# A graph and mixture kernel on one core: every block of x with its own buffer in the prologue, first gathers ahead of the barrier, a lead of three batches

**Trace summary.** How to read it: one execution, slowest core, us unless ns; L and a number is a source line. 1 busy time by engine, 2 the same in 40 slices (tenths; PEclk the granted TensorE clock), 3 DMA queues, 4 the chain that set the end, 5 groups by cost and what they waited for, 6 DMA issues and landing times.

```text
span 1515.7 us, 29482 instructions
## 1 busy us (share of the span) xinstructions
PE 1399.6 (92%) x8986; PEld 1299.5 (86%) x8986; DVE 1174.9 (78%) x3200; ACT 1087.8 (72%) x2221; POOL 885.9 (58%) x917
## 2 busy tenths in 40 slices
PE   4843589999999999999999999999999999999998
PEld 4842477889899998989899998989899998999997
DVE  6553677888888888888888888888888888766664
ACT  5622466777777877787777877777777777677776
POOL 1007777777777777777777777777777773000000
PEclk9555899999999999999999999999999999999999
DMA  7636777767666777767667767767666775444444
GB/s 239 211 137 182 235 240 221 231 209 234 212 208 221 231 219 222 228 214 231 211 206 223 229 218 225 223 211 229 215 205 220 214 229 167 126 137 129 132 131 133
DMA packets 172850, 308.34 MB, mean 203 GB/s; under 512 B 40890, under 2 KB 73462, under 8 KB 172694
## 3 DMA queue, kind: packets, MB, share of 16 engines
q1 hardware_dynamic: 128774, 176.99, 36.4%
q0 software_dynamic: 43920, 129.43, 28.8%
HBM read 285.68 MB, written 20.64 MB: 202 GB/s over the span
## 4 chain that ended last, share of the span: by engine, by line
PE 72%; DVE 7%; ACT 5%; issue 4%; POOL 3%; DMA 1%; DVEq 0%; ACTq 0%; POOLq 0%
PE bank L836 20%; PE bank L841 10%; PE bank L843 10%; PE bank L842 10%; PE bank L885 6%; PE bank L886 5%; PE bank L887 5%; POOL rows L810 3%; ACT rows L990 1%; PE bank L826 1%; ACT h_f L1007 1%; PE bank L905 1%; DMA rows<-xn_table,step 1%; DVE acc L1249 1%; PE bank L898 1%
## 5 line engine op out<-in xcount | busy, mean ns | idle before, releaser
L810 POOL DMA_INDIRECT rows<-xn_table,step x880 | 876.1, 996 | 278.4 <-issue 264.7
L990 ACT ACTIVATE rows<-rows 128x256 f32<-128x256 f32 x880 | 397.3, 500 | 174.4 <-DVE rows L1129 174.4
L836 PE MATMUL bank<-rows,hot 128*128 128x258 f32 x1760 | 468.5, 391 | 14.1 <-issue 13.5
L1007 ACT ACTIVATE h_f<-bank,bn_c,bn_s 128x384 f32<-128x384 f32 (+1 forms) x544 | 352.9, 649 | 147.4 <-PE bank L843 145.0
L836 PEld LDWEIGHTS bank<-rows,hot 128*128 128x128 f32 x1760 | 329.7, 194 | 54.4 <-issue 23.9
L885 PE MATMUL bank<-wh,h_hi 128*128 128x256 f32 x784 | 243.4, 310 | 4.7 <-issue 4.7
L1227 DVE TENSOR_TENSOR h_lo<-h_f,h_hi 128x384 fp32r<-128x384 f32 (+1 forms) x272 | 147.7, 544 | 123.4 <-ACT h_hi L1016 102.2
L886 PE MATMUL bank<-wh,h_lo 128*128 128x256 f32 x784 | 220.7, 282 | 0.0
L887 PE MATMUL bank<-wl,h_hi 128*128 128x256 f32 x784 | 218.5, 279 | 0.0
L1150 DVE TENSOR_TENSOR acc<-acc,bank 128x258 f32 x440 | 183.9, 418 | 34.7 <-PE bank L836 31.8
L841 PE MATMUL bank<-h_hi,wh 128*128 128x384 f32 (+1 forms) x544 | 200.8, 369 | 1.5 <-ACT h_f L1007 1.2
(11 more groups left out here) (174 smaller groups left out, 1900.9 us busy)
## 6 DMA issues: line engine op xcount, KB each, us to landing
wl<-wl_rows SPq DMA_DIRECT2D x408, 256.0 KB, 3.7
hot_t<-dst_rows SPq DMA_DIRECT2D x110, 256.0 KB, 5.0
rows<-xn_table,step POOLq DMA_INDIRECT x880
xn_table<-xnq POOLq DMA_DIRECT2D x6, 1088.0 KB, 5.7
xnq<-in_x SPq DMA_DIRECT2D x6, 1024.0 KB, 6.9
xt_f<-xn_table SPq DMA_DIRECT2D x15, 384.0 KB
xg<-in_x SPq DMA_DIRECT2D x15, 384.0 KB
out<-acc SPq DMA_DIRECT2D x15, 384.0 KB
```

The costliest lines, as they stand in the source:

```text
L810: pool.indirect_dma_start(out=rows[:, r, s, :], out_offset=None, in_=table_ap, in_offset=bass.IndirectOffsetOnAxis(ap=step[:, r, s:s + 1], ...
L836: mm = M(prod[s % 2][:, 0:MW], hot[:, s, h, :], rows[:, k % RING, s * H + h, 0:MW], start=(h == 0), stop=(h == H - 1))
L990: A(rows[:, r, s, 0:D], rows[:, r, s, 0:D], ACT.Copy, scale=rows[:, r, s, D:D + 1]).then_inc(msg_ready, 1)
L1007: A(h_f[:, m, 0:T], zed[m][:, 0:T], ACT.Relu, bias=bn_c[:, layer, 2 * e + m:2 * e + m + 1], scale=bn_s[:, layer, 2 * e + m:2 * e + m + 1]) ...
```

**Starting point.**

| what | before |
|---|---|
| median time of 3 runs | 1518.86 us (1518.67 to 1520.23) |
| profiled execution: own time | 1517.32 us |
| its span | 1515.7 us |
| busy TensorE matmul / weight load | 1399.6 us (92%) / 1299.5 us (86%) |
| busy VectorE / ScalarE / GpSimd | 1174.9 / 1087.8 / 885.9 us |
| mean of the device memory traffic | 203 GB/s |
| TensorE's granted clock, 46 to 143 us | 0.50 of full speed |
| TensorE's granted clock, 300 to 1500 us | 1.00 of full speed |
| first / last gather issued | 113.5 / 1266.6 us |

**Task.**

```python
def ref(x, src, dst, W_dis, Wr, br, ..., Wo, bo):
    # graph part, on xn = layernorm(x)
    q = xn @ W_dis.T * 0.25                       # 16 scores a node
    E = sum(q[src] * q[dst], axis=-1)             # one number an edge
    aij, rij = relu(E), relu(-E)
    A, R = segment_sum(aij, dst), segment_sum(rij, dst)
    XA = segment_sum(xn[src] * aij[:, None], dst)
    x = x + (XA + xn * R[:, None]) / (A + R + 0.01)[:, None]
    # expert part, on z = layernorm(x): all 8 experts, weighted
    w = softmax(z @ Wr + br)                      # 8 gates a node
    h = relu(bn1(einsum('fd,edh->feh', z, W1)))
    h = relu(bn2(einsum('feh,ehk->fek', h, W2)))
    y = einsum('feh,ehd->fed', h, Wo) + bo
    return x + einsum('fed,fe->fd', y, w)
```

**Change tried.** In the prologue x goes straight into the ring that the gathers use later (four chunks) and into the accumulator's memory (the rest), so no load of x waits for a buffer. The zeroing of the accumulator moves behind the last use of that memory. Sorting the edges' first steps and splitting the 12 weights move from VectorE and ScalarE to GpSimd, and the table's stores from GpSimd's queue to ScalarE's. TensorE begins with the blocks of x, takes the edge work between them, and from the eighth pair on runs two extra matmuls of 512 columns ahead of each pair, apart from four pairs that have the selection beside them. GpSimd issues the gathers of batch 0 before the barrier. The lead has three batches, and the steps of a group's front move one to two steps later in its slots.

```diff
-    LEAD = 6
+    LEAD = 3
-        return LEAD - 2 if g == 0 else LEAD + NE * (g - 1) + 2
+        return LEAD if g == 0 else LEAD + NE * (g - 1) + 4
...
+        rows = sb(top, "rows", [P, RING, SUB, ROW], F32)
+        def gather_batch(pool, k):
+            r = k % RING
+            pool.wait_ge(step_in[r], 16 * (k // RING + 1))
+            for s in range(SUB):
+                pool.indirect_dma_start(out=rows[:, r, s, :], ...).then_inc(gathered[r], 16)
...
             def chunk_of(c):
-                return xnq_t[:] if CHUNK[c] == 1 else xnq[:, c % XB]
+                return rows[:, c] if c < XB else x_end[:, FIRST[c] - XB * LC:...]
...
             def _(sp):
-                    if c >= XB and CHUNK[c] > 1:
-                        sp.wait_ge(table_out[c - XB], 16)
...
+                store_low(0, HW // 2)
                 sp.wait_ge(evac, 1)
...
+                store_low(HW // 2, HW)
...
             def _(pool):
-                for c in range(CH):
-                    pool.wait_ge(q_copied, 2 * (c + 1))
-                    pool.dma_start(table_ap[...], chunk_of(c)).then_inc(table_out[c], 16)
+                pool.wait_ge(edges_in, 96)
+                nc.gpsimd.tensor_copy(dst_f[:], dst_i[:]).then_inc(edges_f, 1)
...
+                for u in range(HW):
+                    nc.gpsimd.tensor_copy(w, raw_a[u]).then_inc(high_a, 1)
+                    nc.gpsimd.tensor_tensor(raw_a[u]..., raw_a[u], w..., ALU.subtract).then_inc(low_a, 1)
                 for c in range(CH):
                     pool.wait_ge(table_out[c], 16)
...
+                pool.wait_ge(q_split, 1)
+                gather_batch(pool, 0)
...
             def _(act):
-                A(acc[:, HW * KC * D:], ..., ACT.Copy, scale=0.0).then_inc(zeroed, 1)
+                def store_table(c):
+                    act.wait_ge(q_copied, c + 1)
+                    act.dma_start(table_ap[...], chunk_of(c)).then_inc(table_out[c], 16)
...
             def _(pe):
+                    if WARM <= u and not SEL <= u < SEL + TC:
+                        for _ in range(2):
+                            nc.tensor.matmul(bank[5 + u % 2][:], src_r[:, 0, 0:P], src_r[:, 0:2, :]..., start=True, stop=True)
...
-                    if u == LC // 2:
-                        selection()
+                    if SEL <= u < SEL + TC:
+                        selection(u - SEL)
...
             def _(dve):
+                V.memset(acc[:, Q_AT:], 0.0)
+                dve.wait_ge(low_out_a, 16 * HW)
+                link(V.memset(acc[:, 0:X_AT], 0.0))
...
-            PER = -(-NW // LEAD)
+            PART = [range(0, 5), range(5, 10), range(10, NW)]
...
-                for k in range(NBATCH):
+                for k in range(1, NBATCH):
...
-                    if k == LEAD - 3:
-                        for stage in range(4):
-                            residual(0, stage)
-                    if k == LEAD - 2:
-                        norm(0)
-                    if k == LEAD - 1:
-                        split_x(0)
-                        softmax_1(0)
-                        softmax_2(0)
-                        split_gates(0)
+                    one_hot_t(k + 2)
+                    if k == LEAD - 1:
+                        for stage in range(4):
+                            residual(0, stage)
+                        norm(0)
+                    weights(k + 1)
+                split_x(0)
+                softmax_1(0)
```

More of the change, by code:

```diff
@@ L63, in graph_mixture @@
     TOK = GB * P
-    LEAD = 6
-    LC = 8
-    CHUNK = [LC] * (NB // LC) + [NB % LC]
+    LEAD = 3
+    LC, XB = 8, 4
+    CHUNK = [LC] * (NB // LC - 1) + [LC // 2, LC // 2, 1]
     CH = len(CHUNK)
+    FIRST = [sum(CHUNK[0:c]) for c in range(CH)]
     assert max(MID, N - MID) <= 1 << 12 and STEPS + NB <= 1 << 12
-    assert STEPS <= 512 and sum(SIZE) == NB and NB % LC == 1 and 0 < ETAIL <= TE
+    assert STEPS <= 512 and sum(SIZE) == NB and sum(CHUNK) == NB and 0 < ETAIL <= TE
     def first_block(g):
@@ L113, in graph_mixture @@
         hot_t = sb(top, "hot_t", [P, 2, SUB * P], BF16)
+        rows = sb(top, "rows", [P, RING, SUB, ROW], F32)
+        assert (RING, SUB) == (XB, LC)
         step_dst = step[:].bitcast(F32)
         step_in, bc_in = [sem(f"step_in{r}") for r in range(RING)], [sem(f"bc_in{u}") for u in range(2)]
+        gathered = [sem(f"gathered{r}") for r in range(RING)]
+        def gather_batch(pool, k):
+            r = k % RING
+            pool.wait_ge(step_in[r], 16 * (k // RING + 1))
+            for s in range(SUB):
+                pool.indirect_dma_start(out=rows[:, r, s, :], out_offset=None, in_=table_ap,
+                                        in_offset=bass.IndirectOffsetOnAxis(ap=step[:, r, s:s + 1], axis=0)).then_inc(gathered[r], 16)
         with ExitStack() as pa:
-            XB = 4
-            xnq = sb(pa, "xnq", [P, XB, LC, ROW], F32)
-            xnq_t = sb(pa, "xnq_t", [P, 1, ROW], F32)
             iota_s = sb(pa, "iota_s", [P, STEPS], F32)
@@ L198, in graph_mixture @@
             raw_in_a = [sem(f"raw_in_a{n}") for n in range(HW)]
-            high_a, low_a, low_out_a = sem("high_a"), sem("low_a"), [sem(f"low_out_a{n}") for n in range(4)]
+            high_a, low_a, low_out_a = sem("high_a"), sem("low_a"), sem("low_out_a")
             raw_a = [acc[:, n * KC * D:(n + 1) * KC * D] for n in range(HW)]
-            low_at = [t[:].rearrange("p c e -> p (c e)")[:, n * KC * D:(n + 1) * KC * D] for t in (src_r, dst_r) for n in range(2)]
+            X_AT = HW * KC * D
+            Q_AT = X_AT + (NB - XB * LC) * ROW
+            x_end = acc[:, X_AT:Q_AT].rearrange("p (b r) -> p b r", r=ROW)
+            q_left = [acc[:, Q_AT + n * NB * Q:Q_AT + (n + 1) * NB * Q].rearrange("p (b q) -> p b q", q=Q) for n in range(2)]
+            assert Q_AT + 2 * NB * Q <= NB * MW
             PAIRS = [(c, i, min(2, CHUNK[c] - i)) for c in range(CH) for i in range(0, CHUNK[c], 2)]
@@ L207, in chunk_of @@
             def chunk_of(c):
-                return xnq_t[:] if CHUNK[c] == 1 else xnq[:, c % XB]
+                return rows[:, c] if c < XB else x_end[:, FIRST[c] - XB * LC:FIRST[c] - XB * LC + CHUNK[c]]
             def edges_of_limits():
@@ L227, in _, with load_x, store_low @@
             def _(sp):
+                def load_x(c):
+                    if CHUNK[c] == 1:
+                        sp.wait_ge(cleared, 3)
+                        sp.dma_start(chunk_of(c)[0:TAIL, 0, 0:D], x[(NB - 1) * P:N, :]).then_inc(x_in[c], 16)
+                    else:
+                        sp.dma_start(chunk_of(c)[:, :, 0:D],
+                                     x[FIRST[c] * P:(FIRST[c] + CHUNK[c]) * P, :].rearrange("(b p) d -> p b d", p=P)).then_inc(x_in[c], 16)
+                def store_low(first, last):
+                    for u in range(first, last):
+                        sp.wait_ge(low_a, u + 1)
+                        sp.dma_start(wl_ap[u % 3 * NE + u // 3], raw_a[u]).then_inc(low_out_a, 16)
+                load_x(0)
+                sp.dma_start(wd_in[:], w_dis).then_inc(wd_here, 16)
                 sp.wait_ge(cleared, 2)
@@ L268, in _ @@
                 sp.dma_start(flat[whole * P:STEPS, :], rows_sb[0:STEPS - whole * P, whole, :]).then_inc(rows_out, 16)
[L269 to L276, removed]
+                sp.wait_ge(step_out, 16)
+                for k in range(RING):
+                    sp.dma_start(step[:, k % RING, :], step_ap[:, k * SW:(k + 1) * SW]).then_inc(step_in[k % RING], 16)
+                sp.wait_ge(rows_out, 32)
                 for k in range(2):
                     sp.dma_start(hot_t[:, k % 2, :], rows_ap[k, :].partition_broadcast(P)).then_inc(bc_in[k % 2], 16)
-                for k in range(RING):
-                    sp.dma_start(step[:, k % RING, :], step_ap[:, k * SW:(k + 1) * SW]).then_inc(step_in[k % RING], 16)
+                store_low(HW // 2, HW)
             @block.gpsimd
@@ L358, in _ @@
                     last.then_inc(xn_ready, 1)
-                    if i == 4:
+                    if i == CHUNK[c] // 4 * 2 and c + 1 < CH:
                         deviations(c + 1)
+                    if scored is not None:
+                        store_table(scored)
+                        scored = None
+                    if i == 2 and c >= 1:
+                        scores(c - 1)
+                        scored = c - 1
                     if u >= 1:
                         turned(u - 1)
[L363 to L372, removed]
                 scores(CH - 2)
                 turned(len(PAIRS) - 1)
+                store_table(CH - 2)
                 scores(CH - 1)
+                store_table(CH - 1)
+                act.wait_ge(bn_var, 1)
+                A(bn_d[:], bn_v[:], ACT.Sqrt).then_inc(bn_sd, 1)
@@ L377, in _ @@
+                for c in range(XB, CH):
+                    act.wait_ge(table_out[c], 16)
+                act.wait_ge(q_split, 2)
```

(198 more changed lines are left out.)

119 lines of the change are left out of this document (52 added, 67 removed).

**Predicted.** GpSimd's gathers and TensorE, running almost level, were taken to bound most of the kernel. From 1519 us, 30 for earlier gathers and 19 for the shorter lead came off, giving 1470 us, range 1448 to 1495.

**Outcome.** Change in run time: -0.77%.

| what | before | after |
|---|---|---|
| median time | 1518.79 us (4 runs) | 1507.26 us (4 runs, 1504.9 to 1510.08) |
| profiled execution: own time / span | 1517.32 / 1515.7 us | 1506.75 / 1504.8 us |
| first gather | 113.5 us | 102.8 us |
| first gather of batch 1 | 124.2 us | 125.6 us |
| last gather | 1266.6 us | 1273.7 us |

The ratio after to before is 0.9923, with a 95% interval of 0.9904 to 0.9941: 11.5 us faster, where 49 us were forecast.

What follows compares the result with a forecast made beforehand.

Steps and rivals of the forecast that it cites:

- The lead: End of the kernel: three batches less of lead remove three slots of 6.2 us without gathers, 19 us.
- The forecast's road to a slower kernel: Prologue and lead: half clock, splits and front squeezed into three batches, paid inside slots at 4.2 us each; 1531 us; slower 0.06.
- The rule that the end follows the gathers' start: Steady part: a shift of the first gather moves everything behind it, until the batches end.
- The start of the gathers: Prologue: about 2 us a pair at ScalarE's pace, first gather at 72 to 78 us, batch 1 effectively 30 us earlier.
- The low-clock branch: Prologue: clock stays at half, added matmuls lengthen pairs, gathers start near 105 us; some 27 us gain remain, 1492 us.

Runs made afterwards that it cites:

- the six kernels with a lead of three: Changed kernel and its edits: small loads earlier, low weight parts stored earlier, both, no added matmuls, batch 0's gathers behind the barrier; 1491.13 to 1513.76 us.

**Why the prediction was wrong.**

- **Main cause.** The forecast was a gain of 49 us, 30 from an earlier start of the gathers and 19 from a shorter lead. The change gained 11.5 us, and all of it comes from the shorter lead. With the lead set back to six alone, the changed kernel took 1528.8 us in place of 1507.3, slower than the kernel before (1518.8). The new prologue gave nothing: the stream of gathers from batch 1 on, which the end follows, began at 125.6 us, against 124.2 us before. The barrier ahead of it opened some 12 us later than before, and taking the gathers of batch 0 out from behind it only made up for that.

- **The lead: right.** The forecast was that three batches less of lead move the end by three slots that have no batch, 19 us. Setting the lead back cost 21.5 us, of which a part is a later start of that kernel's gathers; counted from the start of batch 1, the difference is 1402.3 - 1381.5 = 20.8 us, with 1381.5 us as the mean over the six kernels with a lead of three. In the traces the time behind the last gather went from 249.1 to 231.1 us. The forecast's road to a slower kernel, in which splits and front squeezed into three batches let the slots begin as late as before (1531 us), was not taken: the first expert matmul came at 174.1 us in place of 199.4.

- **The rule that the end follows the gathers' start: right.** Six kernels whose batch 1 began anywhere from 108.7 to 134.0 us ended 1379.8 to 1383.1 us after it. With the gathers of batch 0 put back behind the barrier, the kernel took 1513.8 us, 6.5 us more. It is the start of batch 1 that counts: with the stores alone moved the first gather stayed at 102.45 us, and the kernel still gained 6.1 us.

- **The start of the gathers: wrong, and the step that failed.** The forecast counted about 2 us for a pair of blocks, at ScalarE's pace, which gave the table's last store at 66 us, the first gather at 72 to 78 us and the barrier near 90 us, so that batch 1 would go on as if gathers ran from 83 us, 30 us earlier. That is batch 1 at about 93 us; it came at 125.6. The last store was issued at 92.2 us, the first gather at 102.8 us. In the trace, the 33 us go to four places that a count of engine work per pair doesn't show:
  1. TensorE waited 10.9 us for one semaphore that counts 13 small loads, two of which stand behind 3 MB of weights on the queue.
  2. The clock was expected up, held by the added matmuls. It stayed low until about 72 us, and with the added matmuls a pair took 3.42 us until the selection, in place of the 2 us supposed. Seven such pairs make 10 us.
  3. The first gather was taken to wait for the table. It waited for the sorted steps (the lists of rows that each batch gathers): VectorE came to them at 87.1 us, behind the last chunk's statistics, though the selection that they need had ended at 78.2 us, and needed until 95.3, and the store and the reload took until 102.8. Since the table came only near 95 us, the steps alone account for 8 us at most; putting them earlier was not tried.
  4. The barrier was taken to stand behind the clearing of the accumulator alone. The clearing waited 9.4 us for six stores of weights that are queued behind the sorted steps.

  With the small loads put ahead of the weights and the stores ahead of the sorted steps, and nothing else, the kernel took 1491.1 us (batch 1 at 108.7 us): 16 us of the missing 33 come back by mending the first and the last of these, some 7 of them with a rise of the clock near 63 us in place of 72 to 76. With the stores alone moved the kernel took 1501.2 us, with the small loads alone 1502.6. The other 17 us are argued from the trace and not tried; without the added matmuls the kernel took 1504.7 us, no clear change: the selection began 4.9 us earlier, and the clock rose some 4 us later.

- **The low-clock branch: nearer, but not met.** For a clock that stays low the prediction gave a first gather near 105 us and 1492 us. The clock was low until about 72 us, and the first gather came at 102.8 us. That these agree is in part luck: the branch had neither the 10.9 us wait nor the sorted steps in its sum. Had batch 1 followed at once, ten us later, it would have begun near 113 us; the barrier held it until 125.6. So this branch failed at the barrier, and at the cost told next.

- **A cost that was not foreseen.** From the start of batch 1 the kernel with the change and a lead of six needs 1402.3 us, the kernel before 1393.1 us. So some 9 us of the shorter lead's gain are lost again behind the barrier. In the traces 6.6 us of them lie in the stream of gathers (1149.0 us with the lead of six, 1142.4 before; 1148.1 as changed) and 2.3 us behind the last gather (251.4 us, 249.1 before). The stream falls behind late: batch 58 (of 0 to 109) began 593.4 us after batch 1 in the kernel before, 592.8 with the lead of six and 594.5 as changed; batch 94 began 974.1, 978.2 and 979.6 us after it. So this part is not lost in the lead. GpSimd's gathers took 881.0 us as changed in place of 876.1, and waited 18.5 us for TensorE to free a ring place, against 13.8. What the change alters in these slots is where the steps of a group's front stand; that was not tried alone, so the cause of these 9 us stays open.

The account in profiled executions: +1.4 us (start of batch 1) - 21.2 us (lead, 1402.3 to 1381.1) + 9.2 us (behind the barrier, 1393.1 to 1402.3) = -10.6 us; measured 1506.75 - 1517.32 = -10.57 us. The terms are differences between the same three traces, so the sum has to close and proves nothing more.

**What to carry to other kernels.**

An early first transfer is worth only as much as the barrier behind it lets through: read what each engine waits for last ahead of the barrier, and move that. When one semaphore counts many small loads, and when stores share an in-order queue with work that waits, look at what stands in front of each in the queue's program order. A phase that only fills a pipeline (a lead) is worth shortening: here three batches less gave some 21 us, and the gain appeared at the far end of the kernel.

**What the runs showed of the hardware.**

The granted clock reads 1.00 from the start of the trace to 80 us in the changed kernel, yet four turns of 128 columns took 1.05 us at 45 us and 0.60 us at 80 us. The slower ones agree with 1.09 us in the kernel before, where the granted clock reads 0.50. The first clock record in the changed kernel's trace is a rise at 72.0 us. So up to the first record the column shows no measured level, and by the durations TensorE was at the lower of its two levels (1.2 GHz) and at the upper one (2.4 GHz) later. The Trainium skill, page "TensorE: Matmul & The Clock Gate", section "Part 1: The HAM clock gate", says that the throttled state is the default and activity releases it; the durations agree in that the lower level comes first, and the column of the profile shows nothing of it.

TensorE had no gap from 41 to 70 us in the changed kernel (window, columns as in the earlier trace rows) and still kept the lower level to about 72 us; it rose after the selection's matmuls of 440 columns had begun at 68.2 us:
```profile
41.00:70.00 29.00, 29.00 (x120) 26.75 (x120) 16.31 (x67) 13.12 (x28) 10.31 (x11) 1.00 0.25 89
```
In every run of the changed kernel and its edits it rose within the rounds of selection or, in one, 1 us behind them, but not at the same time: near 63 us with both waits removed, near 76 us with the small loads alone moved, near 80 us with the lead of six, whose prologue is the changed kernel's and whose batch 1 began 4.7 us later. The same section of the Trainium skill calls the point of rise run-variable, and these executions agree. It would go some way to explain why the changed kernel's times spread over 5 us (1504.9 to 1510.08); no trace of its other executions shows it.
